# The last group's second token half: down products straight from f32, gate steps one tile earlier, one of the last sums on GpSimd

**Trace summary.** One profiled execution on the slowest core, in us unless ns is written; L12 is line 12 of the kernel. 1 busy time (PEld: TensorE's weight loads), 2 busy tenths in 40 slices (PEclk: granted clock), 3 DMA queues, 4 the chain that ended last, 5 costly groups with the idle time before them and its releaser, 6 DMA issues.

```text
span 800.8 us, 14116 instructions
## 1 busy us (share of the span) xinstructions
PE 794.2 (99%) x3992; PEld 676.7 (84%) x3992; DVE 610.6 (76%) x1259; ACT 465.6 (58%) x837; POOL 57.1 (7%) x116
## 2 busy tenths in 40 slices
PE   9999999999999999999999999999999999999997
PEld 7888888888888888888888888888889999999996
DVE  7988787788788788778778878878863357677776
ACT  6665655565565566555555556655674356666653
POOL 2200000000000000000000000001001130071500
PEclk9999999999999999999999999999999999999999
DMA  9000201003101000500100330000213645517301
GB/s 314 16 1 2 79 1 41 0 1 131 68 1 37 3 0 1 198 1 0 40 0 0 113 112 1 0 1 0 105 34 141 214 164 172 221 56 288 106 1 54
DMA packets 18101, 54.43 MB, mean 68 GB/s; under 512 B 3236, under 2 KB 12020, under 8 KB 15092
## 3 DMA queue, kind: packets, MB, share of 16 engines
q1 hardware_dynamic: 17604, 53.38, 18.9%
q10 hardware_dynamic: 432, 0.39, 0.1%
HBM read 43.28 MB, written 10.49 MB: 67 GB/s over the span
## 4 chain that ended last, share of the span: by engine, by line
PE 98%; DVE 1%; ACT 0%; issue 0%; DVEq 0%; ACTq 0%
PE psG L1196 10%; PE psG L1197 10%; PE psG L1198 10%; PE psU L1196 10%; PE psU L1197 10%; PE psU L1198 10%; PE psY L1196 10%; PE psY L1197 10%; PE psY L1198 10%; PE psY L1274 4%; PE psX L1283 1%; PE psG L1239 0%; PE psG L1345 0%; PE psU L1345 0%; PE psY L1383 0%; DVE hid L1124 0%
## 5 line engine op out<-in xcount | busy, mean ns | idle before, releaser
L500 ACT ACTIVATE act<-psG 128x512 f32<-128x512 f32 x288 | 172.2, 598 | 236.9 <-PE psG L1198 228.2
L741 DVE TENSOR_TENSOR hid<-act,psU 128x512 f32<-128x512 f32 x288 | 197.5, 686 | 109.8 <-ACT act L500 107.6
L694 DVE TENSOR_TENSOR rbuf<-hid,rbuf 128x512 fp32r<-128x512 f32 x288 | 196.9, 684 | 0.0
L506 ACT ACTIVATE rbuf<-hid 128x512 fp32r<-128x512 f32 x288 | 179.8, 624 | 1.3 <-DVE hid L741 1.1
L1196 PE MATMUL psG<-xhi,rbuf 128*128 128x512 f32 (+1 forms) x379 | 142.0, 375 | 0.0
L1197 PE MATMUL psG<-xhi,rbuf 128*128 128x512 f32 (+1 forms) x379 | 140.8, 372 | 0.0
L1196 PE MATMUL psU<-xhi,rbuf 128*128 128x512 f32 (+1 forms) x379 | 140.8, 371 | 0.0
L1197 PE MATMUL psU<-xhi,rbuf 128*128 128x512 f32 (+1 forms) x379 | 140.8, 371 | 0.0
L1198 PE MATMUL psG<-xlo,rbuf 128*128 128x512 f32 (+1 forms) x379 | 140.7, 371 | 0.0
L1198 PE MATMUL psU<-xlo,rbuf 128*128 128x512 f32 (+1 forms) x379 | 140.7, 371 | 0.0
L1196 PE MATMUL psY<-rbuf 128*128 128x512 f32 x288 | 112.0, 389 | 0.0
(11 more groups left out here) (164 smaller groups left out, 774.9 us busy)
## 6 DMA issues: line engine op xcount, KB each, us to landing
rbuf<-w_split SPq DMA_DIRECT2D x14, 1536.0 KB, 6.6
w_split<-h SPq DMA_DIRECT2D x4, 2048.0 KB, 9.9
raw<-in_wsets SPq DMA_DIRECT2D x9, 768.0 KB, 5.3
ebuf<-in_w SPq DMA_DIRECT2D x4, 1024.0 KB, 5.3
wcat<-in_W SPq DMA_DIRECT2D x32, 64.0 KB, 2.2
out_x<-h SPq DMA_DIRECT2D x30, 64.0 KB, 1.6
xT<-in_xt SPq DMA_DIRECT2D x7, 256.0 KB, 5.4
raw<-in_w SPq DMA_DIRECT2D x2, 768.0 KB, 5.6
```

The source lines that it names most:

```text
L500: sc.activation(act[:, c % 2, :], psG[c % 2][:, :], ACT.Silu).then_inc(silu_done, 1)
L506: sc.activation(ring((s - 1) // FC % 2, k, 0), hid[:, k, :], ACT.Copy).then_inc(hi_done, 1)
L694: ve.tensor_tensor(dst, value, hi.bitcast(F32), ALU.subtract).then_inc(done, 1)
L741: ve.tensor_tensor(hid[:, c, :], act[:, c % 2, :], psU[c % 2][:, :], ALU.mult).then_inc(mul_done, 1)
```

**Old kernel.**

| what | before |
|---|---|
| median of 3 runs | 803.23 us (802.96 to 803.41) |
| the profiled execution's own time | 803.37 us |
| its span in the trace | 800.8 us |
| TensorE (PE) busy | 794.2 us, 99% |
| VectorE (DVE) busy | 610.6 us, 76% |
| ScalarE (ACT) busy | 465.6 us, 58% |
| GpSimd (POOL) busy | 57.1 us, 7% |
| mean granted TensorE clock, as a share of full speed | 0.999 |
| chain of work that ended last | PE 98%, DVE 1% |

**Computes.**

```python
def _gated_ffn(x, wi0, wi1, wo):
    g = jax.nn.gelu(x @ wi0, approximate=True)
    l = x @ wi1
    return g * l @ wo
share_out = _gated_ffn(hidden_states, sWi0, sWi1, sWo)
hg = jax.nn.gelu(jnp.einsum('bsd,bdf->bsf', hidden_states, wi0), approximate=True)
hl = jnp.einsum('bsd,bdf->bsf', hidden_states, wi1)
expert_out = jnp.einsum('bsf,bfd->bsd', hg * hl, wo)
gate_in = jnp.concatenate([expert_out[:, 0], share_out[:, 0]], axis=-1)
weights = jax.nn.softmax(jax.nn.relu(gate_in @ g0) @ g1, axis=-1)
w0 = weights[:, 0][:, None, None]
w1 = weights[:, 1][:, None, None]
return expert_out * w0 + share_out * w1
```

**Modification.** The second half's hidden values are no longer split: the down products of the second half read them, and an unsplit copy of the shared down weights, in f32 with one matmul per chunk. That copy is loaded into `wcat`'s first half after the last use of it in layer three. The gate's exponent step moves from tile 10 to tile 9 and its normalisation from tile 11 to tile 10. The sum of the last two samples' expert part and `x` moves from VectorE to GpSimd.

```diff
+        last_w = wcat[:, 0, :, :].rearrange("p j n -> p (j n)")
...
             load_cats(7)
+            sp.wait_ge(l2_ready, NG - 1)
+            sp.dma_start(last_w, wsets[ROUNDS][:, 2 * F:3 * F]).then_inc(last_w_in, 16)
             for g in range(2, LAST):
                 load_pair(2 * g)
...
             scale(1)
 
+            pool.wait_ge(last_scaled, 4)
+            pool.tensor_tensor(part[:, 1, 2:4, :], last_e[:, 1, 2:4, :],
+                               sorted_x(LAST)[:, 2 * P:4 * P].rearrange("p (j n) -> p j n", j=2), ALU.add) \
+                .then_inc(last_sum_ok, 1)
...
-                    if k >= 8:
-                        half_hi(k, 1, k - 8)
                     if k == 9:
                         gate_tanh(NPAIR, GB, 2 * GB)
...
                     if k == 8:
                         gate_relu(NPAIR, GB, 2 * GB)
-                        half_lo(8, 1, 0)
                     if k == 9:
                         gate_max(NPAIR, GB, 2 * GB)
-                        half_lo(9, 1, 1)
+                        gate_exp(NPAIR, GB, 2 * GB)
                     if k == 10:
-                        gate_exp(NPAIR, GB, 2 * GB)
-                        half_lo(10, 1, 2)
-                    if k == 11:
                         gate_norm(NPAIR, GB, 2 * GB)
-                        half_lo(11, 1, 3)
...
             def last_out(j):
-                ve.wait_ge(z_done, 4 + 3 * GB + j // 2 + 1)
+                ve.wait_ge(*((last_sum_ok, 1) if j >= 2 else (z_done, 4 + 3 * GB + 1)))
...
             last_out(0)
             last_out(1)
-            last_sum(1)
             last_out(2)
             last_out(3)
...
             def half_down(h, c):
 
-                pe.wait_ge(slo, 4 * LAST + 4 * h + c + 1)
-                if (h, c) == (0, 0):
+                if h == 1:
+                    pe.wait_ge(mul3, 8 * LAST + 8 + c + 1)
+                    if c == 0:
+                        pe.wait_ge(last_w_in, 16)
+                    pe.matmul(psY[0][:, HW:GT], last_w[:, c * P:(c + 1) * P], hid[:, c, 0:HW],
+                              start=c == 0, stop=c == FC - 1).then_inc(d_done, 1)
+                    return
+                pe.wait_ge(slo, 4 * LAST + c + 1)
```

More of the change, by code:

```diff
@@ L241, in build_kernel @@
                                                   sem("gate_act"))
-        last_scaled = sem("last_scaled")
+        last_scaled, last_w_in, last_sum_ok = sem("last_scaled"), sem("last_w_in"), sem("last_sum_ok")
         z_done, o_done = sem("z_done"), sem("o_done")
@@ L643, in l3_slot, with half_hi @@
                         gate_tanh(mix)
-            def half_hi(k, h, c):
+            def half_hi(k, c):
                 sc.wait_ge(mul3, 8 * LAST + k + 1)
-                if h == 0:
-                    reach(sc, d_done, 4 * LAST + (c - 3 + TL0))
-                sc.activation(shid(c, 0)[:, h * HW:(h + 1) * HW], hid[:, k % 4, 0:HW], ACT.Copy).then_inc(shi, 1)
+                reach(sc, d_done, 4 * LAST + (c - 3 + TL0))
+                sc.activation(shid(c, 0)[:, 0:HW], hid[:, k % 4, 0:HW], ACT.Copy).then_inc(shi, 1)
             def last_group():
@@ L661, in last_group @@
                     if k == 2:
-                        half_hi(1, 0, 0)
+                        half_hi(1, 0)
                     if k in (3, 5, 7):
-                        half_hi(k, 0, k // 2)
+                        half_hi(k, k // 2)
                     if k == 3:
                         gate_tanh(NPAIR - 1, 0, GB)
-                    if k >= 8:
-                        half_hi(k, 1, k - 8)
                     if k == 9:
@@ L1075, in _, with half_lo @@
             l3_slot(NG - 2, 0, NPAIR - 2)
[L1077 to L1080, removed]
+            def half_lo(k, c):
+                ve.wait_ge(shi, 4 * LAST + c + 1)
+                split_lo(shid(c, 1)[:, 0:HW], hid[:, k % 4, 0:HW], shid(c, 0)[:, 0:HW], slo)
             def last_columns():
@@ L1132, in last_group @@
                     if k == 2:
-                        half_lo(1, 0, 0)
+                        half_lo(1, 0)
                         gate_relu(q, 0, GB)
@@ L1139, in last_group @@
                     if k == 4:
-                        half_lo(3, 0, 1)
+                        half_lo(3, 1)
                         gate_weights(q, 0, GB)
                     if k == 6:
-                        half_lo(5, 0, 2)
+                        half_lo(5, 2)
                         for j in range(GB):
@@ L1148, in last_group @@
                         mix6_expert(1)
-                        half_lo(7, 0, 3)
+                        half_lo(7, 3)
                         mix6_expert(2)
@@ L1175, in last_out @@
                                         op0=ALU.mult, op1=ALU.add).then_inc(o_done, 1)
[L1177 to L1182, removed]
+            ve.wait_ge(last_scaled, 2)
+            ve.tensor_tensor(part[:, 1, 0:2, :], last_e[:, 1, 0:2, :],
+                             last_x[:, 0:2 * P].rearrange("p (j n) -> p j n", j=2), ALU.add).then_inc(z_done, 1)
             ve.wait_ge(d_done, TL0 + 4 * LAST + 8)
@@ L1463, in half_down @@
             def half_down(h, c):
-                pe.wait_ge(slo, 4 * LAST + 4 * h + c + 1)
-                if (h, c) == (0, 0):
+                if h == 1:
[6 more added lines that the diff above has]
+                pe.wait_ge(slo, 4 * LAST + c + 1)
+                if c == 0:
                     pe.wait_ge(s_out, LAST)
-                cols = slice(h * HW, (h + 1) * HW)
-                three(psY[0][:, cols], wset(1, 0, 2, c), wset(1, 1, 2, c), shid(c, 0)[:, cols], shid(c, 1)[:, cols],
+                three(psY[0][:, 0:HW], wset(1, 0, 2, c), wset(1, 1, 2, c), shid(c, 0)[:, 0:HW], shid(c, 1)[:, 0:HW],
                       c == 0, c == FC - 1).then_inc(d_done, 1)
```

**Predicted.** TensorE was taken to fill the kernel until its last few microseconds, then ScalarE's scaling and VectorE's last sums set the end. Last outputs ending at about 797.3 instead of 798.58 saved 1.25 us, giving 802.0 us, range 801.4 to 802.7.

**Outcome.** Change in run time: -0.24%.

| what | before | after |
|---|---|---|
| median | 803.43 us (12 runs) | 801.40 us (12 runs, 801.17 to 801.91) |
| ratio after to before | | 0.9976, 95% interval 0.9968 to 0.9983 |
| the profiled execution's own time | 803.37 us | 801.40 us |
| its span in the trace | 800.8 us | 799.6 us |
| time minus span | 2.57 us | 1.80 us |

A forecast was written before the change was run, and what follows sets the result against it.

The forecast's parts named there:

- nothing before the last tiles would change: Tiles 8 to 10 and earlier: savings there are off the path, because TensorE is busy anyhow.
- An f32 product of 256 columns: TensorE's second-half down product: about 0.5 us, costing no less than the three matmuls of the split form.
- the gate would be done ahead of tile 11, and the scaling start near 794.7: Last tiles: gate done before tile 11's product; ScalarE's scaling starts at about 794.7 instead of 795.76, ends about 795.85.
- the product could be read by about 795.9, and the first outputs start at 795.95: Tile 11: values ready at 795.15, f32 product readable by about 795.9, first two outputs from about 795.95 to 796.55.
- GpSimd's sum would take 0.75 us and end at 796.65: Kernel's end: GpSimd's sum of 256 columns takes about 0.75 us and ends at about 796.65, before the last two outputs.
- the outputs would end at 797.3 instead of 798.58, 1.25 us less: Last two outputs: they take 0.61 us after GpSimd's sum, ending at about 797.3; 1.25 us or 0.16% less.
- all behind the last output would be the same: After the last outputs: the stores behind them are the same, with no saving counted.
- The way to a slower kernel: Middle groups: weight load ahead of pair loads makes TensorE wait some 3 us, about 805 us; slower by over 0.2%: 0.03.

**Why the prediction was right, and which term was too small.**

**Main cause.** The kernel went from 803.43 to 801.40 us, mainly because the last four outputs on VectorE end 1.51 us earlier (797.07 instead of 798.58 us), with nothing moved ahead of the last group; the remaining 0.5 us lies behind the last output. Two things had to come early together: the last down product and the gate weights. With the split put back, but the early gate and the sum on GpSimd kept, the kernel took 803.21 us, no better than the 803.35 us of the kernel before beside it. With the gate steps put back, but the unsplit product and the GpSimd sum kept, it took 802.38 us. Putting back only the sum on VectorE gave 801.83 us.

**That nothing before the last tiles would change: right.** The last expert products but one start at 786.01 us before and 786.00 after, and TensorE is busy 755.88 us of the 756 us from 30 to 786 us in both. An f32 product of 256 columns was put at about 0.5 us, no less than three matmuls; it took 0.43 us against 3 x 0.12 = 0.36 us. The Trainium skill, "FP8 and Floating Point Precision", section "TensorE Precision Notes", says that true f32 makes four passes through the array; if each of the three matmuls of the split form counts as one pass, that makes an estimated ratio of 4/3 = 1.33. The trace, with 0.43 to 0.36, shows less, 1.2.

**That the gate would be done ahead of tile 11, and the scaling start near 794.7: right, said 0.2 us too late.** The scaling on ScalarE started at 794.48, right behind the gate's last step (ended 794.45). Tile 11's product on VectorE started at 794.63 (said: 794.7), but not because the gate steps held it, as the prediction had it: it waited the last 0.18 us for ScalarE's GELU of tile 11. What the prediction did not see is that the split stood in the way of the scaling too: in ScalarE's order, the high part of tile 11 comes ahead of the scaling. Before, that part ended at 795.70 and the gate at 795.73, and the scaling started at 795.76. With the split back, the gate was ready at 794.79 and ScalarE still began to scale at 795.97. So dropping the split freed the scaling as well as the product.

**That the product could be read by about 795.9, and the first outputs start at 795.95: right.** They started at 795.84, held by the last f32 product, and that one waited for tile 11's values (ready at 795.05), which is the chain that was forecast.

**That GpSimd's sum would take 0.75 us and end at 796.65: right in its length, said 0.2 us too late.** It took 0.73 us and ended at 796.44, when the second output ended, so the four outputs ran without a gap. VectorE's own sum of that shape takes 0.41 us; GpSimd is slower by 1.8 times, but it works beside VectorE. The Trainium skill, "GPSIMD Engine Reference", section "3.1 Elementwise — side-by-side cycle accounting", gives 1.96 times for an f32 add of 2,048 elements; this trace's 1.8 at 256 elements is near it. The sum's place on GpSimd was worth 0.36 us on the path.

**That the outputs would end at 797.3 instead of 798.58, 1.25 us less: the right mechanism, 0.25 us too small**, by the 0.2 us that the scaling and with it GpSimd's sum came earlier.

**That all behind the last output would be the same: this term was mis-sized.** It was put at nothing (the stores behind are the same), and the release by the last store does follow VectorE's end by 1.8 us in both kernels. But the part of the time that lies outside the span (the stretch that the trace's records cover) fell from 2.57 to 1.80 us. Of these 0.77 us, about 0.4 us is mostly only moved: where GpSimd works late, its closing stands about 0.3 us later inside the span, and the part outside is 0.4 us shorter. One more sum on GpSimd, which nobody read, added to the kernel before, showed it: outside 2.18 us, time 803.17 us, no change clear of noise. The other 0.37 us is left as a saving. It comes with the unsplit products: with them alone, without early gate and without late GpSimd work, the part outside was 2.20 us and the time 802.84 us, 0.50 us less, while VectorE's end had moved by only 0.23 us. That the part outside fell is sure (it is nearly the same in every execution); the 0.50 us itself is just inside the interval of no change. The load of the unsplit weights alone left the part outside at 2.57 us.

So between the two profiled executions the gain is 1.97 us instead of 1.25 us: 0.26 us more on the path and 0.46 us behind it (0.77 us less outside the span, 0.31 us more inside). That the time still lay at the very edge of the range that was given (801.4 to 802.7 us) was partly luck: the forecast started from 803.23 us, the median of three runs, and over 12 runs the kernel before took 803.43 us; from there the lower edge would have been 801.6 us. The gain of 0.24% is of the outcome that was given the chance 0.20, faster by over 0.2%, and not of the one that was given 0.77; its interval, 0.17% to 0.32%, reaches into both.

**The way to a slower kernel** was that the new weight load would make TensorE wait for the pair loads behind it. The load alone gave 803.26 us against 803.34 us, with TensorE busy 219.88 of the 220 us from 560 to 780 us in both: no cost was seen.

**What stays open.** What the 0.37 us outside the span are was not found: the records begin and end with the span. It goes with the unsplit products, which also leave out four instructions on ScalarE, four on VectorE and four matmuls on TensorE; f32 products beside the split work, or leaving out as many other instructions, were not tried. The early gate alone was not run either, without the sum on GpSimd or behind the low parts, nor a split kernel in which ScalarE scales ahead of the last high part.

**What to carry to other kernels.**

When a tail is bound by several engines handing work to each other, look for the one step that holds more than one of its legs: here the split held the product directly, and the gate's scaling through ScalarE's order. The early gate and the sum on GpSimd gained nothing while the split stayed, and the unsplit product alone gained 0.2 us at VectorE's end (0.5 us in the median, not clear of noise); early gate and unsplit product together gained 1.5 us, so such parts are to be tried together before one of them is given up. A slower engine is a good place for the last sum if it runs beside the work that it would otherwise stand in.

**What the runs showed of the hardware that was not expected.**

In the eight kernels run here the time minus the span is the same in all executions of one kernel to within rounding, but not the same between kernels: 2.57, about 2.2 or 1.80 us. Late work on GpSimd and the unsplit products each take about 0.4 us off it, and the two add up: the kernels with neither stand at 2.57 us, with one of them at 2.13 to 2.21 us, with both at 1.79 and 1.80 us. Only the second one leaves a gain in the time; the first mostly moves into the span. The spans of two of these kernels can therefore differ by up to 0.8 us less than their times.

Profiled executions can differ by their first microseconds alone. The expert product of the last group began between 785.45 and 786.18 us in the eight traces, although no edit acts on the path ahead of it. In the execution of the kernel with the sum back on VectorE it began 0.56 us earlier than in the kernel before, and that difference stood already at TensorE's matmul at 35.80 us, which is the one at 36.37 us before. That execution took 801.29 us, 0.54 us under its kernel's median. Ends read from two traces are best compared from a common piece of work ahead of the change.
